# Attention weights turned by DMA and not by TensorE, in a four-layer graph network on eight cores

**Profiler page.** The page is one execution under the profiler, slowest core; times in us unless marked ns, Lnnn a source line. Parts: engine busy times, 40 slices in busy tenths (PEclk is TensorE's granted clock), DMA queues, the critical chain, the costliest instruction groups (busy, mean ns, idle before and its releaser), DMA issues.

```text
span 440.9 us, 9341 instructions; the slowest of 8 cores (431.4 to 440.9 us)
## 1 busy us (share of the span) xinstructions
PE 366.4 (83%) x3632; PEld 272.5 (62%) x3632; DVE 366.6 (83%) x1085; ACT 241.4 (55%) x490; POOL 201.0 (46%) x157
## 2 busy tenths in 40 slices
PE   0677879987999397795698999998798789889877
PEld 0444546744676285583586788876576576667654
DVE  3679997788778899986958876978977989999896
ACT  1575242342434684677276775745353468686772
POOL 3038376785695747254425316327547443330010
PEclk9998999998999789999789999999899989999899
DMA  7983000000004200035000004200001000000002
GB/s 200 304 250 119 29 1 0 1 3 0 1 0 84 98 0 3 1 60 157 1 0 2 1 3 177 93 1 0 1 1 36 2 1 1 20 2 1 20 22 88
DMA packets 8347, 19.73 MB, mean 45 GB/s; under 512 B 1008, under 2 KB 5232, under 8 KB 8304
## 3 DMA queue, kind: packets, MB, share of 16 engines
q1 hardware_dynamic: 8304, 19.14, 14.7%
HBM read 17.57 MB, written 1.57 MB: 43 GB/s over the span
## 4 chain that ended last, share of the span: by engine, by line
DVE 39%; PE 36%; DMA 7%; ACT 7%; issue 5%; POOL 3%; SPq 2%; DVEq 0%
PE psum L900 11%; PE psum L902 10%; PE psum L901 10%; PE psum L928 5%; DVE scores L717 5%; DMA stage_w<-weights 4%; DVE work L581 3%; DMA row<-rows 3%; DVE w_lo L507 3%; DVE at L637 2%; DVE eT_lo L507 2%; ACT work L795 2%; DVE abs_h L729 2%; DVE p_lo L507 2%; DVE e_s L664 2%
## 5 line engine op out<-in xcount | busy, mean ns | idle before, releaser
L900 PE MATMUL psum<-w_hi,hT_hi 128*128 128x384 f16 x264 | 88.9, 337 | 7.3 <-DVE work L581 5.4
L901 PE MATMUL psum<-w_lo,hT_hi 128*128 128x384 f16 x264 | 88.4, 335 | 0.0
L902 PE MATMUL psum<-w_hi,hT_lo 128*128 128x384 f16 x264 | 88.4, 335 | 0.0
L900 PE MATMUL psum<-hT_hi,w_hi 128*128 128x256 f16 x288 | 80.1, 278 | 7.0 <-DVE work L581 2.3
L902 PE MATMUL psum<-hT_hi,w_lo 128*128 128x256 f16 x288 | 80.0, 278 | 0.0
L901 PE MATMUL psum<-hT_lo,w_hi 128*128 128x256 f16 x288 | 80.0, 278 | 0.0
L871 ACT ACTIVATE scores<-scores,max_h 128x128 f32<-128x128 f32 x192 | 59.7, 392 | 15.0 <-DVE max_h L723 13.1
L487 POOL TENSOR_TENSOR p_lo<-work,p_hi 128x768 f16<-128x768 f32 x24 | 44.1, 1839 | 38.5 <-ACT p_hi L784 38.5
L421 POOL TENSOR_TENSOR rstd<-var_e,power 128x2 f32<-128x2 f32 x32 | 22.4, 702 | 74.2 <-DVE var_e L535 37.2
L784 ACT ACTIVATE p_hi<-work 128x768 f16<-128x768 f32 x32 | 26.9, 840 | 42.1 <-DVE work L581 30.8
L581 DVE SCALAR_TENSOR_TENSOR work<-psum,row 128x768 f32<-128x768 f32 x36 | 34.2, 951 | 9.5 <-PE psum L902 6.5
(11 more groups left out here) (124 smaller groups left out, 966.9 us busy)
## 6 DMA issues: line engine op xcount, KB each, us to landing
stage_w<-weights SPq DMA_DIRECT2D x19, 576.0 KB, 8.3
row<-rows SPq DMA_DIRECT2D x2, 960.0 KB, 14.7
x_cur<-x SPq DMA_DIRECT2D x4, 384.0 KB, 8.8
out<-work SPq DMA_DIRECT2D x8, 192.0 KB, 1.9
row<-rows SPq DMA_DIRECT2D x2, 576.0 KB, 5.8
adj_s<-adj SPq DMA_DIRECT2D x4, 128.0 KB, 12.5
lower<-adj_T SPq DMA_DIRECT2D x4, 128.0 KB, 12.3
row<-rows SPq DMA_DIRECT2D x1, 384.0 KB, 3.5
```

The source lines that it names most:

```text
L900: nc.tensor.matmul(dst, lhs[0], rhs[0], start=first, stop=False)
L901: nc.tensor.matmul(dst, lhs[0], rhs[1], start=False, stop=False)
L902: return nc.tensor.matmul(dst, lhs[1], rhs[0], start=False, stop=last)
```

**Timings so far.**

- median of 3 runs: 441.99 us (441.56 to 448.22)
- the profiled execution's span, slowest of 8 cores: 440.9 us (cores 431.4 to 440.9)
- granted TensorE clock, median of either die: 0.962 and 0.964 of 2.4 GHz
- busy ACT, POOL: 241.4 us (55%), 201.0 us (46%)
- DVE's work on the low part of the exponentials (L507 eT_lo) falls in: 155 to 280 us and 355 to 441 us
- DVE small operations: L535, L540 (variance), L544, L555 (scale, shift), L620 (nmax): 4.3, 5.1, 3.8, 5.0, 4.1 us
- POOL L427 and L433 (gain and offset, 128x768): 30.2 and 29.2 us

**Computes.**

```python
h = relu(layernorm(x)); x = x + digcn(h, adj)      # stages 0, 1
h = relu(layernorm(x)); x = x + masked_mha(h, adj) # stage 2
h = relu(layernorm(x)); x = x + directed(h, adj)   # stages 3, 4
h = relu(layernorm(x)); x = x + mha_bias(h, adj)   # stage 5
# digcn, an inner layer
a = softmax(h @ h.T / sqrt(D)); delta = a * adj; attn = delta / (delta.sum(-1) + 1e-10)
ctx = (attn * upper) @ (h @ wl.T + bl) + diag(attn) * (h @ ws.T + bs) + (attn * lower) @ (h @ wr.T + br)
h = relu(norm(ctx) * g + beta)
# directed, an inner layer
u = u_left * triu(adj, 0) + u_right * triu(adj, 1).T      # u_left = h @ (h @ W_left.T).T / sqrt(D), u_right likewise
att = exp(u) * adj; att = att / (att.sum(-1) + 1e-10)
h = relu(norm(att @ (h @ W_lin.T + b_lin)) * a + b)
# the attention of stages 2 and 5, per head
probs = softmax(q @ k.T * scale + bias_or_mask); o = probs @ v   # stage 5 adds o @ Wo.T + bo
```

**Change tried.** The exponentials of four heads are split in SBUF, by ScalarE (`eh`) and GpSimd (`el`), into one float16 tile of 128 x 1024, and the SP queue turns that tile with a DMA transpose into `eT` (`tr`). `pt`, `ph` and `pl` are gone. The softmax of the other four stages runs in place in PSUM: `ue`, `sm1` and `dg` read and write there, `ua` is a predicated copy (`uc`) and one product, and `ub`, `up`, `lw` and `cr` are gone. Small operations on variance, scale and shift move from VectorE to GpSimd (`xv`, `cv`, `cs`, `xs`, `zs`), and `sn` and `un` to ScalarE. After stages 0 and 3 gain and offset are applied by ScalarE on the transposed tile (`gn`), not by GpSimd. ScalarE's queue issues some of the weight loads. x and adj are laid out in HBM by partition. All five lists of steps are new, with new PSUM banks (the lists are left out here).

```diff
+        e16 = sb("e16", [P, J, C, 2, R * P], F16)
+        eT = sb("eT", [P, J, C, 2 * R, P], F16)
...
+                elif kind[:2] == "tr":
+                    j, c = int(digits[0]), int(digits[1])
+                    sp.wait_ge(done["el"], nth[f"el{digits}", s, p])
+                    if uses_before(s, p):
+                        sp.wait_ge(done["pv"], nth[(f"pv{j}", *uses_before(s, p))])
+                    nc.sync.dma_start_transpose(eT[:, j, c, :, :], e16[:, j, c, :, :].rearrange("q k n -> q (k n)")
+                                                ).then_inc(turned[j][c], 16)
...
+                elif kind == "xv" or kind == "cv" and s in DIGCN:
+                    of_part, eps = ("xa", LN_EPS) if kind == "xv" else ("ca", L0_EPS * (SA * SH) ** 2)
+                    gp.wait_ge(done[of_part], nth[of_part, s, p])
+                    last = nc.gpsimd.tensor_scalar(sigma[:, p, 1, :], mv[:, p, :, 1], eps, 1.0, ALU.add, ALU.mult)
...
+                elif kind in ("xs", "zs"):
+                    of_part = "xp" if kind == "xs" else "cp"
+                    gp.wait_ge(done[of_part], nth[of_part, s, p])
+                    for g in range(J):
+                        last = nc.gpsimd.tensor_scalar(shift[:, p, g:g + 1], mv[:, p, g, 0:1], rstd[:, p, g:g + 1], -1.0,
+                                                       ALU.mult, ALU.mult)
...
+                elif kind[:2] == "el":
+                    j, c = int(kind[2]), int(kind[3])
+                    gp.wait_ge(done["eh"], nth[f"eh{j}{c}", s, p])
+                    last = nc.gpsimd.tensor_tensor(e16[:, j, c, 1, :],
+                                                   scores[:, j, R * c:R * c + R, :].rearrange("p h i -> p (h i)"),
+                                                   e16[:, j, c, 0, :], ALU.subtract)
+                    last.then_inc(done["el"], 1)
...
-                    nc.vector.scalar_tensor_tensor(out=e_s[:, p, :, :], in0=u[:, :, 0, :], scalar=U_SCALE,
-                                                   in1=s_bias[:, p, :, :], op0=ALU.mult, op1=ALU.mult)
-                    last = nc.vector.scalar_tensor_tensor(out=at[:, p, :, :], in0=u[:, :, 1, :], scalar=U_SCALE,
-                                                          in1=lower[:, p, :, :], op0=ALU.mult, op1=ALU.mult)
+                    last = nc.vector.tensor_tensor(weights_in("u", s, p), weights_in("u", s, p), lower[:, p, :, :], ALU.mult)
...
-                elif base == "pl":
-                    c = int(digits[1])
-                    v.wait_ge(done["ph"], nth[f"ph{digits}", s, p])
-                    last = lo_part(eT_lo[:, j, R * c:R * c + R, :].rearrange("p h i -> p (h i)"),
-                                   of(f"pt{digits}", s, p), eT_hi[:, j, R * c:R * c + R, :].rearrange("p h i -> p (h i)"),
-                                   SA)
-                    last.then_inc(done["pl"], 1)
...
+                elif kind == "gn":
+                    act.wait_ge(done["T"], nth["T", s, p])
+                    act.wait_ge(done["be"], nth["be", 0, 0])
+                    for c in range(C):
+                        part = of("T", s, p)[:, c * J * P:(c + 1) * J * P]
+                        last = nc.scalar.activation(part, part, ACT.Relu, bias=column("offset" + COLUMN_OF[s], c),
+                                                    scale=column("gain" + COLUMN_OF[s], c))
...
-                elif base == "ph":
+                elif base == "eh":
                     c = int(digits[1])
-                    act.wait_ge(done["pt"], nth[f"pt{digits}", s, p])
-                    if (s, p) != (2, 0):
-                        act.wait_ge(done["pv"], nth[f"pv{j}", *((s, p - 1) if p else (2, PAIRS - 1))])
-                    last = hi_part(eT_hi[:, j, R * c:R * c + R, :].rearrange("p h i -> p (h i)"),
-                                   of(f"pt{digits}", s, p), SA)
-                    last.then_inc(done["ph"], 1)
+                    act.wait_ge(done["ex"], nth[f"ex{digits}", s, p])
+                    if uses_before(s, p):
+                        act.wait_ge(turned[j][c], 16 * (uses(s, p) - 1))
+                    last = hi_part(e16[:, j, c, 0, :], scores[:, j, R * c:R * c + R, :].rearrange("p h i -> p (h i)"), 1.0)
+                    last.then_inc(done["eh"], 1)
...
-                elif base == "pt":
-                    pe.wait_ge(done["ex"], nth[f"ex{digits}", s, p])
-                    for r, h in enumerate(heads(int(digits[1]))):
-                        last = transpose(dst[:, r * P:(r + 1) * P], scores[:, j, h, :])
-                    last.then_inc(done["pt"], 1)
                 elif base == "pv":
                     pe.wait_ge(done["vl" if s == 2 else "vw"], nth["vl" if s == 2 else "vw", s, p])
                     for c in range(C):
-                        pe.wait_ge(done["pl"], nth[f"pl{j}{c}", s, p])
+                        pe.wait_ge(turned[j][c], 16 * uses(s, p))
```

More of the change, by code:

```diff
@@ L11 @@
+import math
 from contextlib import ExitStack
@@ L28 @@
 F16 = mybir.dt.float16
+U32 = mybir.dt.uint32
 ALU = mybir.AluOpType
@@ L34 @@
 SA = 2.0 ** 14
+SE = 2.0 ** 10
 PROJ = 1.0 / SH
@@ L51 @@
 USER = {n: job for job, n in WEIGHT.items()}
[L52 to L56, removed]
+NW, WSLOTS, STAGES = len(WEIGHT), 9, 3
+ROWS = {0: ("bl", "bs", "br"), 1: ("bl", "bs", "br", "gain", "offset"), 2: ("bv",), 3: ("bh",),
+        4: ("bh", "gain", "offset"), 5: ("bv", "bo")}
+SCALED = {0: 3, 1: 3, 2: 0, 3: 1, 4: 1, 5: 1}
 ROW0 = {s: sum(len(ROWS[k]) for k in range(s)) for s in ROWS}
-NR, MOST_ROWS = sum(map(len, ROWS.values())), max(map(len, ROWS.values()))
+ROW_AT = (0, max(len(ROWS[s]) for s in ROWS if s % 2 == 0))
+NR, ROW_ROOM = sum(map(len, ROWS.values())), ROW_AT[1] + max(len(ROWS[s]) for s in ROWS if s % 2)
+COLUMNS = ("bq", "bk", "gain0", "offset0", "gain3", "offset3")
+NCOL = len(COLUMNS)
+COLUMN_OF = {1: "0", 4: "3"}
 SCHEDULE = {
     "sync": (
[4 rows of a table removed]
[7 rows of a table added]
     ),
     "tensor": (
[24 rows of a table removed]
[17 rows of a table added]
     ),
     "scalar": (
[23 rows of a table removed]
[24 rows of a table added]
     ),
     "vector": (
[43 rows of a table removed]
[29 rows of a table added]
     ),
     "gpsimd": (
[10 rows of a table removed]
[16 rows of a table added]
     ),
@@ L232, in banks_before @@
     for kind, s, p, banks in STEPS["tensor"]:
-        before[kind, s, p] = sorted({last[b] for b in banks if b in last})
+        before[kind, s, p] = sorted({reader for b in banks for reader in last.get(b, ())})
         for b in banks:
-            last[b] = reader_of(kind, s), s, p
+            last[b] = tuple((reader, s, p) for reader in readers_of(kind, s))
     return before
@@ L256, in wait_ge, with build @@
             self.seen[sem.name] = value
-def build(nc, x, adj, adj_T, weights, biases, rows, beta, out):
+def build(nc, x, adj, adj_T, weights, columns, rows, beta, out):
     with ExitStack() as ctx:
@@ L310, in build @@
         scores = sb("scores", [P, J, H, P])
-        eT_hi = sb("eT_hi", [P, J, H, P], F16)
-        eT_lo = sb("eT_lo", [P, J, H, P], F16)
+        e16 = sb("e16", [P, J, C, 2, R * P], F16)
+        eT = sb("eT", [P, J, C, 2 * R, P], F16)
         psum = ctx.enter_context(nc.psum_tensor("psum", [P, BANKS, BANK], F32))
-        done = {kind: sem(f"{kind}_done") for kind in TOTAL if kind not in ("ldx", "lda", "ldt", "ldw", "ldb", "ldr", "st0", "st1")}
+        done = {kind: sem(f"{kind}_done") for kind in TOTAL if kind not in (
+            "ldx", "lda", "ldt", "ldw", "ldb", "ldr", "tr00", "tr01", "tr02", "tr10", "tr11", "tr12", "st0", "st1")}
         x_loaded = [sem(f"x_loaded{p}") for p in range(PAIRS)]
@@ L321, in build @@
         r_loaded = [sem(f"rows_loaded{k}") for k in range(2)]
+        turned = [[sem(f"turned{j}{c}") for c in range(C)] for j in range(J)]
         stored = sem("stored")
@@ L347, in wide, with column, wait_rows, load_weight @@
         def wide(name, s):
-            return row[:, s % 2, ROWS[s].index(name), :].unsqueeze(1).to_broadcast([P, J, D])
+            return row[:, ROW_AT[s % 2] + ROWS[s].index(name), :].unsqueeze(1).to_broadcast([P, J, D])
+        def column(name, c):
+            k = COLUMNS.index(name)
+            return col[:, k, c:c + 1]
+        def wait_rows(eng, s):
+            if SCALED[s]:
+                eng.wait_ge(done["rs"], nth["rs", s, 0])
+            else:
+                eng.wait_ge(r_loaded[s % 2], 16 * (s // 2 + 1))
+        def load_weight(queue, eng, n):
+            if n >= STAGES:
+                eng.wait_ge(done["wl"], nth["wl", n - STAGES, 0])
+            queue.dma_start(stage_w[:, n % STAGES, :], weights[:, n, :]).then_inc(w_loaded[n % STAGES], 16)
+        def load_rows(queue, eng, s):
+            if s >= 2:
+                user = {0: "hsb", 1: "zo", 2: "xb", 3: "hhb"}[s - 2]
+                for q in range(PAIRS):
+                    eng.wait_ge(done[user], nth[user, s - 2, q])
+            n, at_row = len(ROWS[s]), ROW_AT[s % 2]
```

(164 more changed lines are left out.)

154 lines of the change are left out of this document (62 added, 92 removed), and 197 rows, old and new, of the table SCHEDULE.

**Outcome.** The edit saved 9.3% of the run time.

The changed kernel takes 401.75 us (median of 4 runs, 399.01 to 402.08), the kernel before 441.77 us in the same comparison. The ratio is 0.907, with a 95% interval of 0.901 to 0.912: 9.3% faster. The profiled execution has a span of 397.3 us, its cores 391.5 to 397.3 us.

What follows compares the result with a forecast made beforehand. The prediction saw no single bound: PE and DVE, each busy 83%, share the chain. From 442 us it took 41 us of their relief and added 11 us for longer routes, giving 412 us, range 393 to 433 us.

Steps and rivals of the forecast that it cites:

- relief counts by its share: Whole kernel: PE and DVE each busy 83%; 47% of DVE's and 43% of PE's saved time leaves the chain.
- The turn: Two attention stages: DMA transposes take 192 transposes from PE (29.1 us) and 48 evictions to eT_lo from DVE (31.6 us).
- the longer route: Ends of both attention stages: subtraction and transfer replace eviction and four transposes, some 4 us each time, about 11 us back.
- TensorE's part of it: Two attention stages: 29.1 us of transposes leave PE; 43% of that, 12.5 us, comes off the chain.
- 22.3 + 6.9 us of small operations: DVE loses max_h (6.9 us) and the small operations of five source lines (22.3 us), counted at 47%.
- the sum: Whole kernel: 29 us from DVE and 12.5 us from PE off the chain, 11 us back, from 442 to 412 us.
- 61 us were forecast in all: DVE's busy time: evictions to eT_lo (31.6 us) and small operations (6.9 and 22.3 us) go, 61 us together.
- not 89 us: SP queue: 24 DMA transposes per attention stage at about 3.7 us each, 89 us; first stage hides them, last close to full.
- GpSimd ends near 270 us of busy time: Whole kernel: GpSimd gains 62 us of subtractions and small operations, loses half the gain and offset passes, ends near 270 us.
- TensorE at 337 us: Whole kernel: PE's busy time falls from 366.4 to 337 us and stays above GpSimd's.
- 41 us of relief: Whole kernel: DVE's 29 us and PE's 12.5 us together take 41 us off the chain.

**Why the prediction was right in time and wrong in its terms.**

The main cause of the gain, as far as the runs show it, is the softmax of stages 0, 1, 3 and 4, which moved from SBUF to PSUM. With all of the change but the DMA transposes the kernel took 406.0 us, against 443 us before; with that softmax alone put back into SBUF it took 429.3 us. That is 23 us of 37 us, and an upper bound, as the lists of steps weren't planned anew for it. It was lost where that softmax is: 20.7 us of it had come up by the first exponential of stage 5. Of the 14 us left, the small operations, moved alone, gained nothing. Gain and offset on ScalarE, the loads (some weights issued by ScalarE's queue, x and adj laid out by partition) and the new lists were not told apart. Some of it comes early: TensorE had begun 200 matmuls after 53.2 us in the kernel before, and after 46.1 us in the one with the softmax put back.

- *The kernel has no single bound; VectorE and TensorE share the chain, so relief counts by its share.* In the kernel before each was busy 83%. But relief that only moves the work brought nothing: with only the small operations moved off VectorE its busy time fell by 23.6 us and the time stayed, 444.4 against 443.2 us. GpSimd, busy 34.0 us longer, took over part of the chain, 14% in place of 3%.
- *The turn (transposes by DMA in place of TensorE) takes 29.1 us from TensorE and 31.6 us from VectorE; 43% and 47% of that, 27 us, leaves the chain, and the longer route gives 11 us back.* This is the step that failed: 16 us net were forecast. With the changed program whole the kernel took 405.6 us, and with the turn alone undone 406.0 us, both in lists from one search. The change's own lists are 4 us faster, so 4 us is the most that these runs credit to the turn. The 24.8 us by which VectorE's busy time was shorter bought nothing that can be seen.
- *TensorE's part of it.* The term was too large: in the kernel before, the transposes overlapped other matmuls and held 20.2 us of TensorE for themselves, not 29.1 us. With the turn TensorE was busy only 9.5 us less. Its other matmuls took 10.8 us more, at a granted clock of 0.96 in place of 0.99 of 2.4 GHz, and some stretches ran at 1.2 GHz; part of that is owed to the other order of steps. It was also idle 10.9 us longer, 5.3 us of it waiting for turned tiles. Putting 192 dummy transposes back into the changed kernel raised the clock from 0.961 to 0.976 and cost 16 us, at most 57% of their 28.2 us. So TensorE's time does count there, and it is the net of the turn that came to nothing. Which part of the longer route, the 57 us of subtractions on GpSimd among them, took back how much stays open.
- *VectorE loses 22.3 + 6.9 us of small operations, 47% of it, 14 us, off the chain.* Moved alone, they were worth nothing. Put back as 104 dummy tensor_scalar operations into the changed kernel they cost 7 us (409.2 against 401.75 us), as 104 tensor_reduce operations 1.5 us. These operations ran long mostly because they waited: some 17 us of their time in the kernel before was blocked time. That is the part of an operation's time above its usual time, and in the kernel before nearly all of it (49.3 of 52.5 us) lay in operations that started while one of GpSimd ran and ended after it.
- *What the sum left out.* It named the softmax in PSUM nowhere, and so put it at nothing without a reason. Its operations had about the same undisturbed time in both traces (median 286 and 296 ns), but those with two inputs in SBUF ran up to 1.9 us beside a GpSimd operation. Averages of 544 and 759 ns for equal 128x128 operations, in groups where a PSUM one took 285 ns, said so in the profile of before:

```profile
L717 DVE CUSTOM_DVE_ANT_0 scores<-psum,adj_s 128x128 f32<-128x128 f32 x96 | 20.8, 285 | 0.0
L637 DVE CUSTOM_DVE_ANT_0 at<-e_s,adj_s 128x128 f32<-128x128 f32 x32 | 16.3, 544 | 4.5 <-ACT e_s L850 4.3
L664 DVE CUSTOM_DVE_ANT_0 e_s<-at,ident 128x128 f32<-128x128 f32 x16 | 11.6, 759 | 0.2
```

  Counted above the tenth percentile of each group, 52.5 us of VectorE's 366.6 us were such waits, and 7.9 us after. So 44.6 of the 78.4 us that VectorE lost were waits, where 61 us were forecast in all.
- *The longer route gives back 11 us at the ends.* The time of one DMA transpose was read well: 3.4 us to land where 3.7 us was estimated. That they follow each other at that distance was not: one landed every 1.38 us, so 24 of them are 33 us and not 89 us, and the queue was far from full. The form of the cost was missed. It is not paid at the ends alone but wherever the fixed order doesn't leave room: with the turn put into lists planned for TensorE's transposes, the kernel took 466.4 us, against 405.6 us with planned lists.
- *GpSimd ends near 270 us of busy time, TensorE at 337 us.* Measured: 249.0 and 340.8 us.

The total, 412 us against 401.75 us, came out close by luck: 41 us of relief were credited to the turn and the small operations, which brought some 4 us at most by these runs, and 40 us came in all, most of it from elsewhere. What stays open is how much of the softmax's 23 us is blocked time (19 us more of it, with VectorE's busy time 16.9 us longer) and how much is the shorter way: GpSimd's addition (5.9 us) and ScalarE's eviction of the context are gone too. Nor is it known how much the lists of the change contribute. The search, applied to the program of before, made the kernel some 3% slower, with 15 us more of blocked time; it planned with durations that knew no blocking, which fits but wasn't tested.

**What to carry to other kernels.**

Compare the minimum, median and maximum of equal operations on VectorE before summing their busy time. A mean far above the median was time blocked behind GpSimd here, and it went away where one input came from PSUM (1887 ns at most before, 334 ns after) or the operation took another form (1793 against 151 ns). Work taken off TensorE was partly paid back by its clock (10.8 us here), so count what the same matmuls take afterwards, and count what the removed ones held for themselves: 20 us where their group showed 28 to 29 us. Work moved from one engine to another is not work saved: it can lengthen the chain where it lands. A change that makes a dependency longer and the engines shorter has to be judged together with its order: here the same program took 405.6 or 466.4 us.

**What the runs showed of the hardware that was not expected.**

- A VectorE operation on two columns took up to 1793 ns as tensor_scalar and at most 151 ns as tensor_reduce, at the same places beside a GpSimd that was busy 61% of the span. The Trainium skill, SBUF — State Buffer, section "Who interferes with whom", says that tensor_reduce never contends on this chip; these two runs agree.
- With 3632 matmuls and transposes both times, TensorE was busy 366.4 us in the kernel before and 354.1 us in the changed kernel with TensorE's transposes in place of the DMA's: the mean granted clock was 0.963 and 0.99, and the same 128x384 matmul took 335 and 327 ns.
- A DMA transpose of 128x1024 float16 within SBUF landed in 3.4 us (3.1 to 7.5 us), and one queue issued them every 1.3 us, which is about 190 GB/s (262,144 bytes in 1.38 us, the mean distance of the last six landings).
